# Graph attention with residual layer norm: the x tile is split into fp16 halves first and then turned by a DMA transpose

## The diff under test

`x_sb` is split before it is turned: ScalarE writes the high and VectorE the low fp16 part of the tile as loaded into `x_parts`, and one DMA transpose of the 128 x 1024 fp16 elements writes both turned parts to `xt`. TensorE's `turn_x` is gone. The projection moves from the start of a TensorE step to behind the second of its four row tiles, and the split of the projected values moves later in the steps of ScalarE and VectorE. The transpose of the row sums' parts uses `aux` instead of `proj`. The new DMA stands last in SyncE's step.

```diff
+        x_parts = sb("x_parts", [P, 2, 2, D], f16)
+        xt = sb("xt", [P, 2, 2, KT * P], f16)
...
 # SyncE, step: the load of x, and at the step's end
-                    wait(sp, xt_done, pb_, STEPS, pt - 1)
+                    wait(sp, xlo_done, pb_, STEPS, pt - 1)
                     sp.dma_start(x_sb[:, pt % 2, :], x_rows[pb_, pt, :, :]).then_inc(x_in[pt % 2], 16)
...
+                if real(b, l, SCORE):
+                    turn_x(b, l)
+            def turn_x(b, l):
+                pb_, pt = place(b, l + SCORE)
+                wait(sp, xlo_done, pb_, STEPS, pt + 1)
+                wait(sp, proj_done, pb_, STEPS, pt - 1)
+                sp.dma_start_transpose(
+                    xt[:, pt % 2, :, :].rearrange("p s (k q) -> p (s k) q", q=P),
+                    x_parts[:, pt % 2, :, :].rearrange("p s d -> p (s d)"),
+                ).then_inc(xt_in[pt % 2], 16)
...
 # ScalarE (low_x on VectorE likewise)
-                nc.scalar.activation(xt_hi[:, pt % 2, :], aux[:, :], ACT.Copy, scale=xscale).then_inc(xhi_done, 1)
+                nc.scalar.activation(x_parts[:, pt % 2, 0, :], x_sb[:, pt % 2, :], ACT.Copy, scale=xscale).then_inc(xhi_done, 1)
...
 # TensorE
-            def turn_x(b, l):
-                pb_, pt = place(b, l + SCORE)
-                wait(pe, x_in[pt % 2], pb_, 16 * STEPS // 2, 16 * (pt // 2 + 1))
-                wait(pe, xlo_done, pb_, STEPS, pt)
-                for k in range(KT):
-                    last = nc.tensor.transpose(aux[:, k * P:(k + 1) * P], x_sb[:, pt % 2, k * P:(k + 1) * P], ident[:, :])
-                last.then_inc(xt_done, 1)
...
             def project(b, l):
-                wait(pe, xlo_done, pb_, STEPS, pt + 1)
+                wait(pe, xt_in[pt % 2], pb_, 16 * STEPS // 2, 16 * (pt // 2 + 1))
...
 # TensorE, step
-                if real(b, l, SPLIT):
-                    project(b, l)
...
                 for k in range(IT):
-                    if makes and k >= ahead:
+                    if makes:
                         rows(mb, ml, k)
                     if k == mask_place and real(b, l, TURN):
                         turn_mask(b, l)
...
+                    if k == 1 and real(b, l, SPLIT):
+                        project(b, l)
```

More of the change, by code:

```diff
@@ L75, in graph_attention_resnorm @@
         x_ring = sb("x_ring", [P, RING, D])
-        xt_hi = sb("xt_hi", [P, 2, KT * P], f16)
-        xt_lo = sb("xt_lo", [P, 2, KT * P], f16)
+        x_parts = sb("x_parts", [P, 2, 2, D], f16)
+        xt = sb("xt", [P, 2, 2, KT * P], f16)
         w_hi = sb("w_hi", [P, KT, D], f16)
@@ L140, in graph_attention_resnorm @@
         proj = pb("proj", [P, D])
-        proj_b = proj[0:PR, 0:P // 2].bitcast(bf16)
         aux = pb("aux", [P, D])
+        aux_b = aux[0:PR, 0:P // 2].bitcast(bf16)
         main = [pb(f"main{k}", [P, D]) for k in range(IT)]
@@ L180, in graph_attention_resnorm @@
         inv_done = sem("inv_done")
-        xt_done = sem("xt_done")
+        xt_in = [sem(f"xt_in{k}") for k in range(2)]
         xhi_done = sem("xhi_done")
@@ L512, in split_x @@
                 pb_, pt = place(b, l + SCORE)
-                wait(act, xt_done, pb_, STEPS, pt + 1)
-                wait(act, proj_done, pb_, STEPS, pt - 1)
+                wait(act, x_in[pt % 2], pb_, 16 * STEPS // 2, 16 * (pt // 2 + 1))
+                if STEPS * pb_ + pt >= 2:
+                    wait(act, xt_in[pt % 2], pb_, 16 * STEPS // 2, 16 * (pt // 2))
                 if pt == 0:
                     wait(act, scale_done, pb_, 1, 1)
-                nc.scalar.activation(xt_hi[:, pt % 2, :], aux[:, :], ACT.Copy, scale=xscale).then_inc(xhi_done, 1)
+                nc.scalar.activation(x_parts[:, pt % 2, 0, :], x_sb[:, pt % 2, :], ACT.Copy, scale=xscale).then_inc(xhi_done, 1)
             def keep_first(b, it):
@@ L548, in step @@
                     take_spread(b + 1, SPREADS[l - 1])
-                if real(b, l, SPLIT):
-                    split_value(b, l)
                 soon = b < 0 and l < STEPS
@@ L556, in step @@
                     exponential(b, l)
+                    if not soon:
+                        split_x(b, l)
                 pb_, pt = place(b, l + RECT)
@@ L563, in step @@
                 rows(l, 0)
-                if real(b, l, SCORE) and not soon:
-                    split_x(b, l)
                 if follows(b):
@@ L571, in step @@
                 rows(l, 1)
+                if real(b, l, SPLIT):
+                    split_value(b, l)
                 e = ends(b, l, 0)
@@ L605, in spread, with turn_parts @@
                 return nc.tensor.matmul(bank[:, 0:n * P], ones[:, :], diagonal, start=True, stop=True)
[L607 to L612, removed]
+            def turn_parts(b, k):
+                wait(pe, spread_read, b, GROUPS + 1, k)
+                wait(pe, parts_made, b - 1, (2 * BITS - 1) * GROUPS, (2 * BITS - 1) * (k + 1))
+                nc.tensor.transpose(aux_b, part_of.rearrange("p i t -> p (i t)"), ident_b[:, :]).then_inc(parts_turned, 1)
             def spread_sums(b, k):
@@ L649, in project @@
                     pe.wait_ge(wlo_done, 1)
-                terms = [(xt_hi, w_hi), (xt_hi, w_lo), (xt_lo, w_hi)]
+                terms = [(0, w_hi), (0, w_lo), (1, w_hi)]
                 for k in range(KT):
-                    for n, (l_, r_) in enumerate(terms):
-                        last = nc.tensor.matmul(proj[:, :], l_[:, pt % 2, k * P:(k + 1) * P], r_[:, k, :],
+                    for n, (side, r_) in enumerate(terms):
+                        last = nc.tensor.matmul(proj[:, :], xt[:, pt % 2, side, k * P:(k + 1) * P], r_[:, k, :],
                                                 start=(k == 0 and n == 0), stop=(k == KT - 1 and n == 2))
@@ L696, in step @@
                     makes = False
[L699 to L702, removed]
-                    project(b, l)
[L704 to L710, removed]
+                mask_place = 2 if makes and b < 0 else 0
                 for k in range(IT):
-                    if makes and k >= ahead:
+                    if makes:
                         rows(mb, ml, k)
@@ L715, in step @@
                         turn_mask(b, l)
-                    if k == 1 and spreads(b, l) in range(GROUPS):
-                        turn_parts(b, l, SPREADS[l])
+                    if k == 0 and spreads(b, l) in range(GROUPS):
+                        turn_parts(b + 1, SPREADS[l])
+                    if k == 1 and real(b, l, SPLIT):
+                        project(b, l)
                 if b < 0 and l == STEPS - TURN:
@@ L722, in step @@
                 if spreads(b, l) is not None:
-                    pb_, pt = place(b, l + SCORE)
-                    wait(pe, xlo_done, pb_, STEPS, pt + 1)
                     if SPREADS[l] == GROUPS:
+                        wait(pe, spread_read, b + 1, GROUPS + 1, GROUPS)
                         spread_max(b + 1)
@@ L820, in part_rows @@
                 nc.vector.tensor_tensor(part_row[:, :, :],
-                                        proj_b.rearrange("r (o c) -> r o c", o=1).to_broadcast([PR, GT, P]),
+                                        aux_b.rearrange("r (o c) -> r o c", o=1).to_broadcast([PR, GT, P]),
                                         own[:, :, :], ALU.mult).then_inc(terms_done, 1)
@@ L907, in low_x @@
                 nc.vector.scalar_tensor_tensor(
-                    out=xt_lo[:, pt % 2, :], in0=aux[:, :], scalar=xscale, in1=xt_hi[:, pt % 2, :],
+                    out=x_parts[:, pt % 2, 1, :], in0=x_sb[:, pt % 2, :], scalar=xscale, in1=x_parts[:, pt % 2, 0, :],
                     op0=ALU.mult, op1=ALU.subtract).then_inc(xlo_done, 1)
@@ L968, in step @@
                     low_prob(b, l)
-                    low_value(b, l)
                 rows(l, 0)
@@ L983, in step @@
                 cast_mask(b, l, 1)
+                if real(b, l, SPLIT):
+                    low_value(b, l)
                 rows(l, 2)
```

## What the kernel has to compute

```python
# x (8, 2048, 512) f32, adj (8, 2048, 2048) int32, W (512, 512), a (1024, 1)
Wh = jnp.matmul(h, W)
s_i = Wh @ a[:F_out, 0]
s_j = Wh @ a[F_out:, 0]
e = leaky(s_i[:, :, None] + s_j[:, None, :])          # slope 0.2
e = jnp.where(adj > 0, e, -9e15)
attention = softmax(e, axis=1)
h_prime = leaky(jnp.einsum('bij,bjf->bif', attention, Wh))
out = layernorm(x + h_prime, axis=-1)                 # eps 1e-5
```

## Where the time went without the edit

| what | value |
|---|---|
| median of 3 runs | 1922.2 us |
| the profiled execution: time, span of its trace | 1922.85 us, 1921.0 us |
| TensorE busy (granted clock 0.988 in the mean) | 1866.7 us, 97% |
| VectorE busy | 1567.8 us, 82% |
| ScalarE busy | 1174.7 us, 61% |
| GpSimd busy | 300.1 us, 16% |
| one call, VectorE: score mask L864, low part of attention L875 | 2271 ns, 2280 ns |
| one call, VectorE: row add L920, mask cast L900, low part of x L907 | 685 ns, 684 ns, 751 ns |
| one call, VectorE: a row sum of the next batch L780 | 678 ns |

### Profiler output for the unedited kernel

One profiled execution on the slowest core, in us unless ns is written; L12 is line 12 of the kernel. 1 busy time (PEld: TensorE's weight loads), 2 busy tenths in 40 slices (PEclk: granted clock), 3 DMA queues, 4 the chain that ended last, 5 costly groups with the idle time before them and its releaser, 6 DMA issues.

```text
span 1921.0 us, 28720 instructions
## 1 busy us (share of the span) xinstructions
PE 1866.7 (97%) x10326; PEld 934.4 (49%) x10326; DVE 1567.8 (82%) x2437; ACT 1174.7 (61%) x1467; POOL 300.1 (16%) x401
## 2 busy tenths in 40 slices
PE   2899999999999999999999999999999999999997
PEld 1454455545555455554455445555455544555543
DVE  8859879798797978889788897979879798787656
ACT  4876556766567646766557655576656755566522
POOL 3001013010130102201022010321003110130007
PEclk7899999999999999999999999999999999999999
DMA  6534435442454434543355443554345443453204
GB/s 213 165 128 136 127 123 185 152 157 89 151 188 148 143 110 150 178 158 124 105 176 170 139 142 110 176 179 140 109 132 177 154 145 114 138 186 126 67 0 154
DMA packets 208317, 271.89 MB, mean 142 GB/s; under 512 B 10928, under 2 KB 142000, under 8 KB 208176
## 3 DMA queue, kind: packets, MB, share of 16 engines
q1 hardware_dynamic: 208176, 270.05, 43.0%
HBM read 236.45 MB, written 33.55 MB: 141 GB/s over the span
## 4 chain that ended last, share of the span: by engine, by line
PE 95%; DVE 2%; issue 1%; ACT 1%; DMA 0%; POOLq 0%; SPq 0%; POOL 0%; ACTq 0%; DVEq 0%
PE main L674 23%; PE main L676 23%; PE main L675 23%; PE proj L653 17%; PE turned L630 6%; PE aux L639 3%; DVE junk_d L790 1%; PE aux L617 0%; DMA prob_lo<-in_L_gnn_W 0%; DVE acc L864 0%; PE proj L612 0%; DVE prob_lo L875 0%; ACT score L476 0%; DVE junk_d L761 0%; PE main L685 0%
## 5 line engine op out<-in xcount | busy, mean ns | idle before, releaser
L674 PE MATMUL main<-val_hi,prob_hi 128*128 128x512 f16 x2032 | 770.4, 379 | 0.0
L675 PE MATMUL main<-val_lo,prob_hi 128*128 128x512 f16 x2032 | 770.1, 379 | 0.0
L676 PE MATMUL main<-val_hi,prob_lo 128*128 128x512 f16 x2032 | 770.1, 379 | 0.0
L920 DVE TENSOR_TENSOR acc<-main,acc 128x512 f32<-128x512 f32 x384 | 262.9, 685 | 131.8 <-PE main L676 131.8
L676 PEld LDWEIGHTS main<-val_hi,prob_lo 128*128 128x128 f16 x2032 | 198.8, 98 | 239.6
L476 ACT ACTIVATE score<-si,s 128x2048 f32<-128x2048 f32 x124 | 247.3, 1994 | 103.4 <-DVE prob_lo L875 103.4
L875 DVE TENSOR_TENSOR prob_lo<-score,prob_hi 128x2048 f16<-128x2048 f32 x124 | 282.7, 2280 | 32.4 <-ACT prob_hi L500 32.4
L507 ACT ACTIVATE val_hi<-proj,inv 128x512 f16<-128x512 f32 x128 | 88.2, 689 | 352.4 <-PE proj L653 352.4
L500 ACT ACTIVATE prob_hi<-score 128x2048 f16<-128x2048 f32 x124 | 236.2, 1905 | 108.8 <-PE main L676 108.8
L674 PEld LDWEIGHTS main<-val_hi,prob_hi 128*128 128x128 f16 x2032 | 198.8, 98 | 209.6
L675 PEld LDWEIGHTS main<-val_lo,prob_hi 128*128 128x128 f16 x2032 | 198.8, 98 | 209.1
(11 more groups left out here) (100 smaller groups left out, 1418.3 us busy)
## 6 DMA issues: line engine op xcount, KB each, us to landing
adj_sb<-in_adj SPq DMA_DIRECT2D x256, 512.0 KB, 3.6
x_ring<-in_x SPq DMA_DIRECT2D x240, 256.0 KB, 3.9
x_sb<-in_x SPq DMA_DIRECT2D x128, 256.0 KB, 3.9
out_y<-acc SPq DMA_DIRECT2D x28, 768.0 KB, 3.6
out_y<-acc SPq DMA_DIRECT2D x22, 512.0 KB, 2.8
prob_hi<-in_x SPq DMA_DIRECT2D x4, 1024.0 KB, 11.1
prob_lo<-in_L_gnn_W SPq DMA_DIRECT2D x4, 256.0 KB, 5.5
prob_lo<-in_L_gnn_a SPq DMA_DIRECT2D x1, 512.0 KB, 4.7
```

Of the source, the lines that this page charges most:

```text
L674: nc.tensor.matmul(main[k][:, :], ph, val_hi[:, first + j, :], start=(j == 0), stop=False)
L675: nc.tensor.matmul(main[k][:, :], ph, val_lo[:, first + j, :], start=False, stop=False)
L676: last = nc.tensor.matmul(main[k][:, :], pl, val_hi[:, first + j, :], start=False, stop=(j == GT - 1))
L920: nc.vector.tensor_tensor(acc[:, it, :], main[k][:, :], acc[:, it, :], ALU.add).then_inc(freed_vec, 1)
```

## Expected

The prediction took TensorE, 97% busy, to bound the kernel: 1922 us less 55 us of transposes gives a floor of 1867 us, and 8 us for pipeline fill and batch changes make 1875 us, range 1863 to 1915 us.

## Timing with the edit

The edit saved 1.8% of the run time.

The changed kernel takes 1887.49 us (median of 4 runs, 1887.09 to 1887.77) against 1922.28 us before: ratio 0.982, 95% interval 0.9807 to 0.9832. It is 34.8 us faster, where the four transposes alone were put at 55 us.

The account below looks back on a forecast made before the run.

Parts of the forecast that it names:

- The transposes are worth 0.43 us times 128 tiles, 55 us: On TensorE: dropping four f32 transposes per tile, 0.43 us for each of 128 tiles, saves 55 us, floor 1867 us.
- the loop of two steps: Projection, value split, VectorE's next step, transpose, projection two steps later: 28 us less 12 leaves some 16 us for waiting and landing.
- up to 4: SyncE's queue, steps summing rows for the next batch: loads hold the transpose up to 4 us more, which still fits.
- 8 us together: Pipeline fill and changes of batch: a few us lost at each, 8 us together, added to the floor of 1867 us.
- landings that lie bare: While the pipeline fills: each landing of the DMA transpose lies bare, costing a few us.
- The strongest way to the other side: DMA transpose taking 20 us from wait to landing: two steps take 32 us, not 28, run some 2100 us; slower: 0.20.
- The forecast of 5 points of queue share: DMA queue, at 43% for 270 MB: 33.5 MB more adds some 5 points at the rate of plain loads.

## Afterwards

### Why the prediction came close, and where it was off

The main cause of the gain: four f32 transposes per tile, 0.43 us, left TensorE, which sets the time, and the DMA transpose that replaced them is hidden. An ordinary step went from 14.28 to 13.85 us, and no wait of TensorE for the turned x shows.

- "The transposes are worth 0.43 us times 128 tiles, 55 us": right in size, shown by the step.
- "The DMA transpose fits into the loop of two steps, also behind the loads for the next batch's sums, with little to spare": right in the outcome, and the move of the projection is what makes it fit, but its terms were off. In four of the steps that sum rows SyncE held the transpose 3.6 to 6.2 us, not "up to 4", and it landed as little as 4.6 us ahead of its projection; in the other steps of the full pipeline it lands 7 to 12 us ahead. With the projection back at the head of the step the kernel took 2001.25 us and TensorE waited 77.5 us for the turned x, nearly all of it four times a batch, since SyncE held the transpose behind loads that wait for VectorE's sums; TensorE's granted clock also fell to 0.50 in these steps, for 54.6 us in all. With the value split back too, so that the DMA transpose stood alone, it took 1974.67 us.
- "A few us are lost while the pipeline fills and a few at the changes of batch, 8 us together": this term is the step that failed. It measured about 20 us, 4 at the start and 16 at the seven batch changes, so the time was 1887.5 and not 1875 us. The 4 us at the start fit the forecast in size only, which is luck: it put them down to landings that lie bare, but there too each transpose landed 1.1 us or more ahead of its projection, and what grew are TensorE's waits for VectorE, those of the mask's transposes to 7.2 us from 0.7 and those of the first row tiles for the low part of the values to 6.9 us from 4.6. For the batch changes the forecast gave no cause; the loss there came from the move and not from the new DMA. VectorE takes 14.64 us for a step at a batch change, TensorE now 13.85. Before, TensorE's mask transposes had 5.2 us of room behind VectorE's read of the last ones, and the batch change used up 4.1 of them without a wait. After the change 2.2 us of room were left ahead of the batch change: 0.44 us went with the shorter step and 2.59 us, the length of the projection, with its place between those transposes and a row tile that VectorE adds ahead of its next read. With the projection alone back at the head of the step the room was 4.75 us and the mask's waits at the batch changes were gone. The value split behind the projection also made VectorE wait 1.69 us for ScalarE in two of the steps.
- The room can be had back from either side. With VectorE's normalisation cut to one column at the batch changes, which leaves all batches but the last without their layer norm, the kernel took 1874.02 us; with only ScalarE's part of the value split moved ahead of its copies, 1878.28 us. With projection and value split in their old places and the DMA transpose issued ahead of the waiting loads, it took 1875.87 us: the transposes' gain with most of the move's cost gone, though 0.5 to 1.0 us a batch change stayed as waits for the turned x. The move of the projection was a remedy for the order of SyncE's queue.
- "The strongest way to the other side is a transpose that takes 20 us from wait to landing": it lands in 3.1 us. What could turn the result was not the transfer but its place in the queue, which is how the kernel without the move of the projection (2001.25 and 1974.67 us) came out slower than before.

The 4 us at the start were not tried apart. Which part of the move (the projection's place or the split's) costs how much of the 16 us isn't settled either: 9.2 us came back with an earlier split alone, and the projection alone back at the head took the mask's waits away but brought larger ones.

The Trainium skill, "DMA: Bandwidth & Descriptors", section "Rules for kernel authors", advises to issue a DMA early and to wait on its semaphore late. The runs agree: waiting late (the changed kernel, 1887.5 us) and issuing early (1875.9 us) each hide the 3.1 us, but for 2.1 us of waits in the second, and doing neither took 1974.67 us.

### What to carry to other kernels

When an operand starts to come through a DMA, look first at what stands ahead of it in the issuing engine's queue: a load that waits for another engine holds everything behind it, and issuing the urgent transfer first (1875.9 us) was worth more here than moving its consumer back (1887.5 us). When work moves within the busiest engine's step, measure the room between each producer and consumer over the heaviest stretch, here 5.2 us down to 1.1 at a batch change, and not in the mean step; VectorE, 82% busy in the mean, was slower than TensorE in five steps of sixteen before the change (75.5 against 71.4 us). Shortening the busiest engine's step by 0.43 us also takes that much room from the engine it waits for: 5.2 us became 4.75 with the projection in its old place.

### What the runs showed of the hardware

- The transpose lands in 3.1 us (median), against 3.9 us for the plain load of the same 256 KB into `x_sb` before, which comes from HBM while the transpose stays in SBUF. It does so with small packets: q1 has 135,168 more, 1,056 for each transpose, with 33.57 MB, 248 bytes a packet. The plain loads of the changed kernel land later, `x_sb` in 5.2 us and `adj_sb` in 4.8 instead of 3.6; why was not tested.
- Its share of the DMA engines is larger than its bytes: 53.9% of 1885.9 us less 43.0% of 1921.0 us is 190 us of all 16 engines, or 1.49 us for each transpose; the packets of 512 bytes and more took the same in both, 829 against 827 us. The plain traffic before took 826 us for 270 MB, which would be 0.80 us for 0.262 MB. The forecast of 5 points of queue share was 11, without harm here.
- The Trainium skill, "Advanced Engine Details and Errata", section "X-Bar Transpose (TRN2)", calls such transposes as fast as regular DMAs. For the landing time the trace agrees; for the engines' time it does not: 1.49 against 0.80 us.
- The issue of a transpose takes 1.23 us of SyncE's queue, that of a plain load of `x_sb` 0.50 us.
